# Second attention layer: value matmuls behind the first score matmul of a step, first-pass heads in the order 0, 2, 3, 1

## The diff under test

In the second layer's slots the value matmuls (with the copy of at_pv to SBUF where a half ends) move from the end of a step to a place behind its first score matmul, and the first-pass matmuls move from behind the first and second score matmul to behind the second and third. The second layer's first pass takes its heads in the order 0, 2, 3, 1 in place of 0, 2, 1, 3. The first layer's order stays. With four first-pass matmuls, a step was b a a b a a b b pv and becomes b pv b a a b a a b.

```diff
--- before.py
+++ after.py
@@ -85,7 +85,7 @@
                 if n <= 0:
                     continue
                 per = 2 if n <= HALF // 2 else 1
-                for j in (0, 2) if per == 2 else (0, 2, 1, 3):
+                for j in (0, 2) if per == 2 else (0, 2, 1, 3) if causal else (0, 2, 3, 1):
                     self.chunks.append((qt, kh, list(range(j, j + per)), n))
 
         self.quads = []
@@ -204,17 +204,23 @@
             at, q = (s, q) if q < p.nq else (s + 1, q - p.nq)
             bs = [("b", at, q * GH + j) for j in range(GH)] if at < SLOTS else []
             half = (len(ass) + 1) // 2
-            out += bs[:1] + ass[:half] + bs[1:2] + ass[half:] + bs[2:]
+            at, q = (s, i + 1) if i + 1 < p.nq else (s + 1, 0)
+            values = []
+            if at < SLOTS:
+                values.append(("pv", at, q))
+                if q in plan_of(at).half_end:
+                    values.append(("oev", at, plan_of(at).half_end.index(q)))
+            if p.causal:
+                out += bs[:1] + ass[:half] + bs[1:2] + ass[half:] + bs[2:]
+            else:
+                out += bs[:1] + values + bs[1:2] + ass[:half] + bs[2:3] + ass[half:] + bs[3:]
             if s + 1 < SLOTS:
                 if i == p.m_step:
                     out.append(("m", s + 1, 0))
                 if i == p.mt_step:
                     out.append(("mtr", s + 1, 0))
-            at, q = (s, i + 1) if i + 1 < p.nq else (s + 1, 0)
-            if at < SLOTS:
-                out.append(("pv", at, q))
-                if q in plan_of(at).half_end:
-                    out.append(("oev", at, plan_of(at).half_end.index(q)))
+            if p.causal:
+                out += values
             out += rows.get((s, i), [])
     return out
```

## What the kernel has to compute

```python
x = x + _layernorm(_L0_attn_ref(_layernorm(x), ...))       # causal, scores + slope * (i - j)
x = x + _layernorm(_L0_ffn_ref(_layernorm(x), ...))
# inside _L0_ffn_ref:
scores = jnp.einsum('bqhd,bkhd->bhqk', q, k) / math.sqrt(dh)
attn = jax.nn.softmax(scores, axis=-1)
out = jnp.einsum('bhqk,bkhd->bqhd', attn, v).reshape(b, s, d)   # then @ Wo + bo, layer norm, experts
```

## Baseline

| what | before |
|---|---|
| median of 3 runs | 1682.81 us (1682.65 to 1683.82) |
| profiled execution | 1682.8 us, span 1681.1 us |
| TensorE matmul busy | 1424.7 us, 85% |
| VectorE busy | 1296.1 us, 77% |
| ScalarE busy | 1097.2 us, 65% |
| exp, L474 | x1792, 557 ns mean |
| row maxima, L589 | x1664, 661 ns mean |
| value matmuls, L424 | x3584, 566 ns mean |

### Profiler output for the unedited kernel

One profiled execution on the slowest core, in us unless ns is written; L12 is line 12 of the kernel. 1 busy time (PEld: TensorE's weight loads), 2 busy tenths in 40 slices (PEclk: granted clock), 3 DMA queues, 4 the chain that ended last, 5 costly groups with the idle time before them and its releaser, 6 DMA issues. The chain is left out here.

```text
span 1681.1 us, 27511 instructions
## 1 busy us (share of the span) xinstructions
PE 1424.7 (85%) x9143; PEld 712.0 (42%) x9143; DVE 1296.1 (77%) x2638; ACT 1097.2 (65%) x2256; POOL 536.7 (32%) x624
## 2 busy tenths in 40 slices
PE   3389999999999999999999999999999831999400
PEld 3145555555555443443344333433343221788300
DVE  4378888889888989999999999999998023655355
ACT  4036677677676557778777787778777820999444
POOL 5114544534525322340122312323141406000274
PEclk9569999999999989999999999999999965999855
DMA  6402241322322222133221122102210124788322
GB/s 168 145 28 73 84 133 50 112 81 65 102 89 72 74 71 66 43 90 91 69 65 53 52 64 78 54 32 75 61 46 33 57 78 131 224 247 248 110 63 69
DMA packets 105822, 148.96 MB, mean 89 GB/s; under 512 B 13236, under 2 KB 63164, under 8 KB 105680
## 3 DMA queue, kind: packets, MB, share of 16 engines
q1 hardware_dynamic: 100348, 138.18, 28.0%
q0 software_dynamic: 4096, 8.40, 1.7%
q10 hardware_dynamic: 1236, 0.62, 0.2%
HBM read 78.70 MB, written 67.13 MB: 87 GB/s over the span
## 5 line engine op out<-in xcount | busy, mean ns | idle before, releaser
L474 ACT ACTIVATE at_probs<-at_b 128x512 f32<-128x512 f32 (+3 forms) x1792 | 866.3, 557 | 380.8 <-PE at_b L411 376.2
L589 DVE TENSOR_REDUCE at_mx<-at_a 128x1 f32<-128x512 f32 (+3 forms) x1664 | 992.0, 661 | 89.5 <-PE at_a L393 28.3
L411 PE MATMUL at_b<-fq,km 64*128 64x512 f32 (+3 forms) x1792 | 669.1, 439 | 16.7 <-ACT at_probs L474 13.3
L388 PE MATMUL at_a<-km,fq 64*128 64x512 f32 (+2 forms) x1664 | 549.9, 453 | 46.3 <-DMA fq<-rest 35.2
L411 PEld LDWEIGHTS at_b<-fq,km 64*128 64x128 f32 x1792 | 295.9, 187 | 405.0 <-ACT at_probs L474 340.5
L424 PE MATMUL at_pv<-at_probs,at_vst 128*32 128x512 f32 (+3 forms) x3584 | 442.0, 566 | 0.0
L388 PEld LDWEIGHTS at_a<-km,fq 64*128 64x128 f32 x1664 | 273.8, 191 | 146.2 <-DVE at_mx L589 82.9
L747 POOL TENSOR_SCALAR_AFFINE_SELECT at_probs<-at_probs 128x512 f32<-128x512 f32 x128 | 81.5, 636 | 284.0 <-ACT at_probs L474 283.1
L1653 POOL DMA_INDIRECT t_got<-expert_out,t_out_pos x64 | 63.5, 993 | 171.4 <-issue 171.4
L424 PEld LDWEIGHTS at_pv<-at_probs,at_vst 128*32 128x32 f32 x3584 | 71.0, 108 | 104.2 <-issue 49.2
L393 PE MATMUL at_a<-half_mask,half_ident 64*128 64x128 bf16 (+1 forms) x768 | 108.7, 251 | 0.0
(11 more groups left out here) (237 smaller groups left out, 1254.2 us busy)
## 6 DMA issues: line engine op xcount, KB each, us to landing
t_w<-w_parts SPq DMA_DIRECT2D x46, 512.0 KB, 4.4
sums<-at_osb SPq DMA_DIRECT2D x64, 256.0 KB, 2.0
fq<-query SPq DMA_DIRECT2D x128, 96.0 KB
km<-key SPq DMA_DIRECT2D x128, 96.0 KB
w_parts<-at_parts SPq DMA_DIRECT2D x16, 512.0 KB, 3.0
query<-at_q_hi SPq DMA_DIRECT2D x24, 256.0 KB, 3.1
key<-at_k_hi SPq DMA_DIRECT2D x24, 256.0 KB, 3.7
t_x_tok<-expert_rows SPq DMA_DIRECT2D x23, 256.0 KB, 4.8
```

Of the source, the lines that this page charges most:

```text
L388: mm = pe.matmul(scores, fq[g][rows_, qt * P:(qt + 1) * P], km[g][rows_, first:first + k, kh * HALF:kh * HALF + w], start=True, stop=not d ...
L411: pe.matmul(b_bank[k % B_BANKS][:, 0:w], km[g][rows_, j % 2, kt * P:(kt + 1) * P], fq[g][rows_, q0:q0 + w], start=True, stop=True).then_in ...
L474: act.activation(probs[t % PROBS][:, j, 0:w], b_bank[k % B_BANKS][:, 0:w], ACT.Exp).then_inc(exp_done, 1)
L589: dve.tensor_reduce(mx[:, kh, qt, heads[0]:heads[0] + k], bank_of(step)[:, 0:k * w].rearrange("p (k w) -> p k w", k=k), AX.X, ALU.max).the ...
```

## Measured

New time over old: 0.9969, so close to no change.

| what | before | after |
|---|---|---|
| median | 1682.66 us (10 runs, 1680.27 to 1684.06) | 1677.69 us (10 runs, 1674.22 to 1680.77) |
| ratio | | 0.9969, 95% interval 0.9959 to 0.998 |
| profiled execution | 1682.8 us, span 1681.1 us | 1677.71 us, span 1676.0 us |
| VectorE busy | 1296.1 us | 1285.2 us |
| ScalarE busy | 1097.2 us | 1098.6 us |

What follows compares the result with a forecast made beforehand. The prediction took a TensorE-ScalarE loop to set the step, with VectorE close behind and becoming the limit. Savings of 38 us in steps with reductions and 8 us in the last 17 made 46 us, to 1637 us, range 1621 to 1657.

Steps and rivals of the forecast that it cites:

- The failed step: Second-layer steps: ScalarE holds up to three score banks (about 1.5 us) during 1.0 us of value matmuls, closing its 0.53 us gap.
- The 8 us of the last slot's steps: End of the second layer, no first-pass work left: the last 17 steps fall from 2.60 to about 2.15 us.
- The 38 us of the steps with reductions: About 239 steps: VectorE gives back 17 of its idle 19.5 us in 300, 0.16 us a step.
- The rate of 0.62 us per reduction: VectorE fed without a gap: 13 reductions in 8.03 us, so about 2.45 us for the four of a step.
- a way to the other side: Reductions in bursts with a longer pause: VectorE starves some 0.2 us a step, then about 1690 us; slower given 0.02.
- The order of the heads: Neighbouring matmuls alternate between the array's row halves throughout, relieving TensorE; nothing more booked, as VectorE takes over as the limit.

## Looking back

### Why the prediction was wrong

**The failed step: that the value matmuls, put behind one score matmul, leave ScalarE enough scores to work through.** The prediction took that score matmul to find its bank free early, so that three full banks would cover the 1.0 us of value matmuls. With three banks, score matmul k waits for exp k - 3. A step has four, so the one just ahead of the value matmuls always waits for the exp of the one just behind the previous value matmuls. That holds for the old order "b b b b pv" and for the new "b pv b b b" alike (b a score matmul, pv the value matmuls), since both are the same endless sequence; with four first-pass matmuls in the step, the new list is the old one shifted, too. The loop, read off the kernel after: value matmuls 1.00 us; 0.53 us from the first score matmul behind them to the start of its exp; 0.65 us until that exp has released the waiting score matmul; 0.42 us until the next value matmuls start. It adds up to 2.60 us, in the kernel before as well, with 0.53 to 0.54 us in which ScalarE idles. Two runs show that it is this loop. With the second layer's reductions over half the width VectorE idled over 1 us in a step, and the step stayed at 2.60 us. With a fourth score bank (and one less for the first pass) ScalarE ran 32 exps without a gap, 2.03 us for four.

**What was forecast from it did not come.** The 8 us of the last slot's steps were lost outright, since those steps kept 2.60 us. The 38 us of the steps with reductions rested on VectorE becoming the limit; it idled more than before, 22.7 us in place of 19.5 in the 300 us from 900 on. The rate of 0.62 us per reduction was read rightly (four take 2.47 us by it, not quite the 2.45 of the prediction), but it was a bound and not the pace of the step.

**The 5 us that did come are from a meeting that the prediction did not see.** In four slots of the kernel before, VectorE's merge of the row maxima started 0.1 to 0.4 us behind 2.5 us of GpSimd's work in SBUF. Two operations of 0.19 us took 0.92 to 1.21 us each, TensorE idled 1.5 to 1.8 us behind them, its clock then fell to half, and ScalarE waited 2.5 to 4.0 us where 0.54 is the rule. In the slot at 830 us the clock's mean went from 1.00 (828 to 831 us) to 0.52 (833 to 836 us), and the value matmuls took 1.93 us in place of 1.06. That the clock fell behind this idle time agrees with the Trainium skill, "TensorE: Matmul & The Clock Gate", section "What's actually happening", which says that the array has two rates, 1.2 and 2.4 GHz, and that idleness brings the lower one.

The change moved the value matmuls and the copy of their bank forward; SyncE's fetch for GpSimd stands behind the store of that copy, so GpSimd's work came 2.5 us earlier against the merge and was over in time. Keeping the two apart with a single wait, in the old step order, took the kernel from 1682.98 to 1673.09 us. The main cause of the measured gain is therefore the end of this meeting, worth 9.9 us by itself. The traces agree. A merge stands once in a slot; the four gaps from one merge to the next that begin with a meeting took, together, 201.0 us before, 189.1 us with the wait alone and 189.9 us with the change. The Trainium skill, "SBUF — State Buffer", section "Who interferes with whom", states that VectorE and GpSimd share one pair of SBUF ports, that a VectorE operation with two SBUF inputs contends for it with a GpSimd operation that reads SBUF, and that with a cast in a two-port mode the one that was issued first keeps the pair for its whole operation while the other is blocked. The trace agrees, as GpSimd was first by 0.1 us both times at 830 us and each of the two operations ended 0.04 us behind GpSimd's; whether the cast ran in such a mode, no run shows. The reductions of 512 columns, which read PSUM, were not held up: 462 of them ran beside such GpSimd work in the kernel before, and the longest took 0.70 us.

**Half of that or more is given back by the new step order.** The prediction named a way to the other side: reductions come in bursts with a longer pause, as the values and three score matmuls lie between them, and VectorE starves. In plain steps that is no change, since the old cycle has the same between two bursts, and nothing of it is seen. The order differs only in where row work lies: in the old one right behind the value matmuls, in the new one ahead of the last score matmul before them. There it has a cost. The other twelve gaps between the second layer's merges took, together, 542.3 us before, 542.4 us with the wait alone and 549.7 us with the change: 7.4 us. By the median times it is some 5 us, 9.9 for the wait alone less 5.0 for the change.

Idle time of VectorE ahead of reductions that TensorE ended rose from 13.2 to 33.2 us, of which 9.5 us were only moved from operations of the row work (11.6 to 2.1 us). But most of the cost goes with TensorE's clock, a term that the prediction did not have. From 620 to 1340 us it fell to half five times in the kernel after; with the wait alone it fell once, as in the kernel before apart from the meetings, and at each of the four further times the kernel lost 1.3 to 1.4 us, 5.4 us in all. At the logits VectorE's pause was 2.79 us with the lower clock and 1.58 us in the same step order where the clock stayed up (old head order), against 1.36 us before. A further 2.2 us were lost where the layer starts. With the row work put between the first-pass matmuls the longest pause at these logits fell to 0.60 us, the clock fell once, the twelve gaps took 542.0 us and the kernel 1673.35 us. So the cost hangs on where row work stands. Whether the pauses or the clock come first in it, and why the clock falls at one of these places and not at another, stays open.

**The order of the heads was left out of the sum, and that was right, but not for the reason given.** The prediction booked nothing for it as VectorE would become the limit, and VectorE did not. Alone it gave 1684.58 us against 1682.98, a ratio of 1.0013 (1.0003 to 1.0022), slightly slower. Without it the change took 1677.8 us, as with it.

### What to carry to other kernels

Write the order of a pipelined loop as an endless cycle before pricing a move in it: a rotation changes nothing about a loop that closes through a fixed number of buffers. When a long operation blocks the producer, ask how many buffers the consumer can hold at the moment when it starts, with the wait of the last one counted. When a small operation takes several times its usual length in a few places, look at what the neighbour engine does in those microseconds, for a meeting can cost more than a reordering gains. When two kernels differ by a few microseconds, compare their times between fixed marks, such as the merges here, before crediting one cause: a gain and a loss can hide in one number.

### What the runs showed of the hardware

Two VectorE operations of 0.19 us took 1.21 and 1.18 us beside GpSimd's work in SBUF, and the damage was larger than the 2.0 us: each of the four meetings cost about 3 us (11.9 us less in the four gaps with the wait alone). TensorE's clock fell to a mean of 0.52 of full speed over the 3 us that followed 1.8 us of idleness. It also fell, to 0.55, behind twelve matmuls of only 8 columns with a single score matmul between them and the value matmuls, while the page counts TensorE as busy for all of that stretch. The same sequence with the old head order left it at 1.00 (910 to 913 us). With the twelve behind the value matmuls, as in the old step order, it stayed at 1.00 in the kernel before and fell to a mean of 0.64 (910 to 913 us) with GpSimd's wait added. The sequence by itself therefore does not tell whether the clock falls.
